# Order of VectorE's work around the edge sums of a graph layer: the block sum ahead of the one-hots

**Profiler page.** The page is one execution under the profiler, slowest core; times in us unless marked ns, Lnnn a source line. Parts: engine busy times, 40 slices in busy tenths (PEclk is TensorE's granted clock), DMA queues, the critical chain, the costliest instruction groups (busy, mean ns, idle before and its releaser), DMA issues. The chain is left out here.

```text
span 1960.8 us, 33619 instructions
## 1 busy us (share of the span) xinstructions
PE 1764.4 (90%) x10571; PEld 1519.7 (78%) x10571; DVE 1368.9 (70%) x2919; ACT 1093.3 (56%) x3267; POOL 1230.4 (63%) x1270
## 2 busy tenths in 40 slices
PE   5778789999999999999999999999999963999994
PEld 3367679887988798889887988798899952887773
DVE  6988797879787978797879787978577767010113
ACT  5533355565556555655565556555666642776762
POOL 1001477677767776777677767776776611777773
PEclk9989899999999999999999999999999986999997
DMA  7524533343333333333333333333344421344557
GB/s 258 190 86 128 158 98 106 94 122 105 108 97 117 104 106 98 114 104 108 99 115 103 109 99 116 104 106 98 115 139 132 135 93 55 103 144 133 163 160 231
DMA packets 133406, 237.95 MB, mean 121 GB/s; under 512 B 26915, under 2 KB 84040, under 8 KB 133228
## 3 DMA queue, kind: packets, MB, share of 16 engines
q0 software_dynamic: 59584, 161.78, 27.2%
q1 hardware_dynamic: 67200, 67.57, 11.0%
q10 hardware_dynamic: 6444, 6.40, 0.9%
HBM read 197.24 MB, written 39.37 MB: 121 GB/s over the span
## 5 line engine op out<-in xcount | busy, mean ns | idle before, releaser
L266 POOL DMA_INDIRECT bins_G<-xn_scratch,bins_row_i x621 | 605.6, 975 | 235.9 <-issue 163.0
L1381 ACT ACTIVATE edge_weighted<-edge_hots,bins_scale 128x128 f32<-128x128 bf16 x2058 | 638.4, 391 | 30.3 <-DVE edge_row_hots L1438 30.1
L266 POOL DMA_INDIRECT bins_xg<-xn_scratch,bins_row_i x408 | 399.3, 979 | 151.3 <-issue 106.3
L1372 ACT COPY edge_A<-edge_ap 128x384 f32<-128x384 f32 x343 | 164.5, 480 | 559.0 <-PE edge_ap L1320 559.0
L1433 DVE TENSOR_TENSOR edge_hots<-bins_numbers,bins_recb 128x768 bf16<-128x768 bf16 x343 | 190.4, 555 | 209.7 <-PE edge_ap L1320 203.4
L1343 PE MATMUL edge_op<-bins_G,edge_weighted 128*128 128x256 f32 x1242 | 314.1, 389 | 14.1 <-DVE all_xn L1450 13.9
L1320 PEld LDWEIGHTS edge_ap<-edge_weighted,edge_row_hots 128*128 128x128 f32 x2058 | 278.6, 192 | 33.6 <-issue 9.1
L1320 PE MATMUL edge_ap<-edge_weighted,edge_row_hots 128*128 128x128 f32 x2058 | 287.2, 276 | 7.0 <-ACT edge_weighted L1381 4.7
L1348 PE MATMUL edge_op<-bins_win,edge_A 128*128 128x256 f32 x1176 | 287.4, 381 | 0.0
L1343 PEld LDWEIGHTS edge_op<-bins_G,edge_weighted 128*128 128x128 f32 x1242 | 220.4, 191 | 42.9 <-DVE all_xn L1450 17.2
L1348 PEld LDWEIGHTS edge_op<-bins_win,edge_A 128*128 128x128 f32 x1176 | 224.5, 191 | 30.8
(11 more groups left out here) (355 smaller groups left out, 2324.1 us busy)
## 6 DMA issues: line engine op xcount, KB each, us to landing
exp_ys<-ys_scratch SPq DMA_DIRECT2D x12, 1024.0 KB, 7.0
bins_G<-xn_scratch,bins_row_i POOLq DMA_INDIRECT x621
bins_xg<-xn_scratch,bins_row_i POOLq DMA_INDIRECT x408
ln_xin<-in_x SPq DMA_DIRECT2D x12, 512.0 KB, 5.3
xn_scratch<-ln_xnb ACTq DMA_DIRECT2D x12, 512.0 KB, 5.8
xnT_scratch<-ln_xT SPq DMA_DIRECT2D x12, 512.0 KB, 6.8
bins_xg<-xn_scratch SPq DMA_DIRECT2D x12, 512.0 KB, 3.9
all_xn<-in_x SPq DMA_DIRECT2D x12, 512.0 KB
```

The source lines that it names most:

```text
L266: pool.indirect_dma_start(out=self.G[t % self.AHEAD][:, i, :], out_offset=None, in_=xn_dram, in_offset=bass.IndirectOffsetOnAxis(ap=self.r ...
L1372: nc.scalar.copy(A[:, j, :, :].rearrange("p c s -> p (c s)"), ap[j][:, :]).then_inc(a_kept, 1)
L1381: last = nc.scalar.activation(weighted[:, t % 2, i, :], hots[:, t % 2, i // 2, :, i % 2], ACT.Copy, scale=scale[:, b, i:i + 1])
```

**Starting point.**

| what | value |
|---|---|
| time, median of 3 runs | 1962.26 us (1962.23 to 1963.77) |
| the profiled execution's own time | 1962.53 us |
| its span | 1960.8 us |
| TensorE busy, whole span | 1764.4 us (90%) |
| VectorE busy, whole span | 1368.9 us (70%) |
| ScalarE busy, whole span | 1093.3 us (56%) |
| one group, 1005 to 1206 us: TensorE, VectorE, ScalarE busy | 193.71, 164.02, 114.17 us of 201, granted clock 1.00 |
| TensorE matmuls idle for VectorE's block sum (L1450), all 343 steps | 34.1 us in 34 waits (L1343), 8.2 us in 9 waits (L1338) |
| VectorE idle for TensorE's ap products (L1320), 400 to 1500 us | 167.0 us in 116 waits |

**Computes.**

```python
msgs = values[:, None] * xn[dst]
gnn = jax.ops.segment_sum(msgs, src, num_segments=6250)   # 200000 edges
x = x + gnn + mix(xn)                                     # mix: linear attention
x = x + moe(layernorm(x))                                 # 8 experts, top 2
```

**Modification.** In each step VectorE does the sum of two steps back first and then the one-hots of the next step; before, the one-hots came first. The step number runs through the group border: the sums of a group's last two blocks are done in the first two steps of the next group, each ahead of that step's one-hots, where before both stood at the border, after the one-hots of the next group's block 0 and ahead of those of block 1. The instructions and their waits are the same.

```diff
                 for q in range(NQ):
                     for b in range(NB):
+                        t = q * NB + b
+                        if t >= 2:
+                            finish(*divmod(t - 2, NB))
                         if b + 1 < NB:
                             one_hots(q, b + 1)
-                        if b >= 2:
-                            finish(q, b - 2)
                         if q + 1 < NQ:
                             bins.dve_share(dve, q + 1, b)
                         else:
@@
                         one_hots(q + 1, 0)
                         if q + 2 == NQ:
                             nc.vector.tensor_reduce(most1[:, :], bins.most[:, :], AX.X, ALU.max).then_inc(flag_in, 1)
-                    finish(q, NB - 2)
-                    if q + 1 == NQ:
-                        route(NB)
-                    finish(q, NB - 1)
+                finish(LASTQ, NB - 2)
+                route(NB)
+                finish(LASTQ, NB - 1)
```

**Predicted.** TensorE was taken to bound the edge stage, mostly waiting for VectorE's block sum; 1.26 + 1.26 + 0.4 = 2.9 us a group, about 17 us over six groups, less a little, gave 1946 us, with 1940 to 1955 us 8 times in 10.

**After the run.** Change in run time: -1.0%.

| | before | after |
|---|---|---|
| time, median of 4 runs each, same chip | 1962.45 us (1962.23 to 1963.77) | 1942.41 us (1940.77 to 1944.14) |
| ratio | | 0.9897, 95% interval 0.9879 to 0.9914 |
| span of the profiled execution | 1960.8 us | 1942.4 us |
| edge stage: first to last step's ap products | 1374.38 us | 1354.03 us |
| one group, step 0 to the next group's step 0 (q = 4) | 197.08 us | 193.66 us |

The kernel became 20.0 us faster. In the two profiles the edge stage is 20.35 us shorter and the rest of the program 1.95 us longer. That rest lies within the spread between profiles: over the twelve of this study the stage's first step stands anywhere between 215.85 and 222.40 us, though only the edge stage differs in their code.

What follows compares the result with a forecast made beforehand.

Steps and rivals of the forecast that it cites:

- A head start: In each of two VectorE bursts a group, the sum placed first saves 1.26 us once, not at every wait.
- The last group, without binning: The last group of the edge stage, with lighter VectorE work, was to give nearly nothing.
- the hidden part: Ahead of a burst, the sum done inside VectorE's 1.39 us wait for ap products starts the next share 0.32 us earlier.
- The border term: At the group border, VectorE no longer stands 1.27 us ahead of block 1's one-hots, saving about 0.4 us a group.
- bursts that end early: Over the six groups with binning, a little was taken off the gain of about 17 us for these.
- The strongest objection: In VectorE-bound steps, one-hots ending 0.32 us later make ap products wait for weights: near 1968 us; chance of slower 0.04.

**Why the prediction was right, and what it left out.**

The change took 20.0 us off 1962.45 us (ratio 0.9897, interval 0.9879 to 0.9914). The prediction said 1946 us, a gain of 16 us; the kernel took 1942.4 us.

**The cause.** TensorE sets the pace of the edge stage, except where VectorE's share of the binning is long. There VectorE works without a break, falls behind, and TensorE stands for the block sum that frees its accumulator: 42.3 us in 43 waits over the stage before, 23.3 us in 28 waits after. The sum now stands ahead of one-hots that are not needed as soon, and is done inside a wait that VectorE had anyway. The stage, 1374.38 us before, takes 1354.03 us. With the sum ahead of the one-hots and nothing else changed, it took 1354.82 us, so this order is nearly the whole gain.

**A head start is paid once for each stretch, not at every wait: right.** The prediction took 0.94 us for the one-hots that the sum no longer follows, and 0.32 us for the sum done inside the wait, 1.26 us for each of two stretches in six groups. The group that was read (the fifth) gained 1.27 us in steps 8 to 24 and 1.27 us in steps 36 to 49; all six gained 6.6 us and, without the clock's part below, 6.7 us, where 7.6 us each were predicted. The last group, without binning, gained 0.0 us, as predicted. That VectorE's total decides there was shown by adding to it: an addition of 0.42 us in five steps of the main stretch cost 0.44 us each time, and the same additions in steps 24 to 28 cost nothing. When the sum was made to wait for the ap products as well, about 0.37 us a stretch were lost, near the 0.32 us of the hidden part.

**The border term: about right, for waits that either half of the change clears.** The prediction gave 0.4 us a group to the border, 2.4 us in all, because VectorE no longer waits there for the last step's products. Steps 0 to 6 gained 2.9 us. With the new border and the old order inside a group they gained 2.7 us, with the old border and the new order 1.8 us: both clear much of the same waits, and the continuous order on top of the new order adds 0.8 us to the edge stage (1354.82 against 1354.03 us).

**A third place: put at nothing.** The prediction counted two long stretches a group. There is a shorter one in steps 6 to 8, where VectorE makes the block one-hots of the next binning. In three of the six groups TensorE waited 0.50 us for the sum there; the change makes each of these 0.8 us shorter, and with 0.1 us from the other groups that is 2.5 us. The new order alone brings the same 2.5 us and the new border alone nothing. The prediction read one group and one border, and in that group TensorE does not wait at this place.

**The sum of the terms.** In the two profiles the gain of 20.4 us is 6.6 and 6.7 us in the two long stretches, 2.9 at the border, 2.5 in steps 6 to 8 and 1.7 of the clock. The prediction's terms give 17.5 us, from which it took a little off for bursts that end early and said 16. That allowance was borne out, 13.3 us instead of 15.1 in the two stretches. What it fell short by is the third place and the clock.

**The clock: not in the prediction.** A wait of 1.6 to 1.9 us can cost more than its length. In the profile of the kernel before, TensorE's granted clock fell to 0.50 behind one such wait. The step and the one behind it took 7.11 and 4.29 us; in the kernel with the new border alone, which has the same order and the same wait of 1.86 us there but no fall, they took 5.87 and 3.86 us, 1.7 us less. In the profile after, the longest wait behind the first step is 1.65 us and no fall follows it. How often such falls happen in the runs that were only timed is not known, so the clock's share of the measured 20.0 us stays open. In a profile they can cancel a real gain: the kernel with the new border alone won 2.8 us in steps 0 to 8, showed three falls, and its edge stage came out 0.1 us longer than before; its timed runs too are level with the kernel before (ratio 1.0003, 0.9994 to 1.0013).

**The strongest objection: its mechanism exists and costs almost nothing.** It was that the one-hots, 0.32 us later, would make TensorE wait for ScalarE's weights in many steps, for 1968 us. Weight loads do wait for the weights more often: 10.4 us in 28 waits after, 1.7 us in 4 before. These lie in the busy stretches, right behind TensorE's waits for the sum. With the sums of seven blocks of each group left out, and TensorE's waits for them too, the time stayed (1944.1 us, ratio 0.9895; the change 1942.4 us on another chip, ratio 0.9897): the waits came back as waits for the weights, and the steps took the same time to 0.02 us in the group that was read. Only one group became shorter, by 1.0 us, where the last crowded step has extra products that need nothing from VectorE or ScalarE. Elsewhere the two limits lie within about 0.2 us of each other, so a sum placed still earlier should bring little by itself; that was not run.

**What still costs.** The waits that are left are VectorE's work in a few crowded steps. Giving the first operations of VectorE's slot work (a part of the binning) a step of their own and moving one merge piece from step 38 to step 39 brought the kernel to 1926.9 us with the new order and to 1942.2 us with the old one.

**What to carry to other kernels.**

In an engine's program order, what another engine waits for at once goes ahead of what it needs a step later, and best into a wait that the engine has anyway. Price such a move as one head start for each stretch in which the engine falls behind, not as the sum of the waits, and look for what stands right behind the wait that is removed. After that, even out the work between steps: here that was worth 15.5 us on top of the order's 20.

**What the runs showed of the hardware.**

TensorE's granted clock fell from 1.00 to 0.50, from 2.4 to 1.2 GHz, within 1.5 us of the end of a single wait of 1.62 to 1.89 us, in a stage where it was busy over 96% of the time. In the kernel with the new border alone it stayed at 0.50 from about 575.4 to 578.8 us, and six products that take 1.46 us took 2.77 us. Most such waits had no fall behind them: the twelve profiles have 27 of 1.6 us or more behind the stage's first step, up to 1.95 us, and six falls. One of five waits of 1.86 us or more had one in the profile of the kernel before, and three of four with the new border alone; one fall each stands behind waits of 1.68 and 1.62 us in two other kernels. What decides it stays open.

The price of a fall depends on who sets the pace. At the end of a stretch, with TensorE ahead as the limit again, it was 1.64 to 1.69 us in four comparisons of steps with the same order. Inside a stretch that VectorE's work limited it was nothing, in the one case on record: the step took 1.56 us more and the next one 1.56 us less.

One addition of VectorE, 128x256 float32, took 0.42 us, and lengthened the edge stage by 0.44 us where VectorE had fallen behind and by nothing where it still waited for TensorE.
